# The prologue of a chunked-attention layer: normalisation per tile, copies on ScalarE, and the second block's turn moved in among the key projections

## The diff under test

- The inverse deviation of block 0 is computed for each tile as its statistics come, and VectorE normalises tile t-1 after the statistics of tile t. `x` tile 0 is loaded by SyncE's queue, ahead of the constants.
- ScalarE, not VectorE, copies block 0's turned tiles out, and the turns alternate between two banks (`TB`, `AVB`). ScalarE loads its tables for the logarithm and for gelu with one-element activations ahead of their use.
- Block 0's feature-major x lies in `q_fm[1]` (`xn_first`), which block 1's queries fill later. So `xn_fm` is free, and block 1 is normalised, turned and copied out while block 0's last four key projections run.
- Block 1's first query projection now stands ahead of block 0's value means and of step 0's scores.

```diff
     for st in range(4):
-        fill(("xnt", st), TB)
+        fill(("xnt", st), AVB if st % 2 else TB)
...
+    xn_first = q_fm[1]
...
+    def xn_of(i):
+        return xn_fm if i else xn_first
+    def turned(t):
+        cols = xn_of(t // 4)[:].rearrange("p (ec f) -> p ec f", ec=8)
+        b = bank[("xnt", t)][0]
+        return cols[:, :, t % 4 * 128:t % 4 * 128 + 128], b
...
+            sp.dma_start(out=x_tile(0), in_=x_h[0:128, :]).then_inc(d_x[0], 16)
             sp.dma_start(out=ident_b[:], in_=identb_c.ap()).then_inc(d_cst, 16)
...
-            for t in range(4):
+            for t in range(1, 4):
...
                         qk(i + 1, 0)
-                    if n:
-                        scores(n)
-                        scores2(n)
+                    if n == 0:
+                        value_means(0)
+                    scores(n)
+                    scores2(n)
...
             for j in range(16):
                 qk(0, j)
+                if j >= 12 and nsc > 1:
+                    xn_turn(j - 8)
             for s in range(8):
                 value(0, s)
-            value_means(0)
-            scores(0)
-            scores2(0)
-            if nsc > 1:
-                for t in range(4, 8):
-                    xn_turn(t)
...
-            for t in range(4):
+            ln_stats(0)
+            for t in range(1, 4):
                 ln_stats(t)
+                ln_apply(t - 1)
+            ln_apply(3)
             ve.wait_ge(d_cst, 48)
             after_own(ve.tensor_scalar(bq_eff[:], bq_f, 0.125, None, ALU.mult))
-            normed(0)
...
                 for t in range(4, 8):
                     ln_stats(t)
+                normed(4)
             k_means(0)
             for s in range(8):
                 v_out(0, s)
             vm_add(0)
-            maxima(0)
-            shift2(0)
-            if nsc > 1:
-                normed(4)
...
+            def inverse_std_of(t):
+                ac.wait_ge(v_stat, t + 1)
+                ac.activation(rstd[:, t:t + 1], mv[:, 2 * t + 1:2 * t + 2], AF.Ln,
+                              bias=eps[:]).then_inc(s_own, 1)
+                ac.wait_ge(s_own, t + 1)
+                ac.activation(rstd[:, t:t + 1], rstd[:, t:t + 1], AF.Exp,
+                              scale=-0.5).then_inc(s_rstd, 1)
+            def xnt_out(t):
+                ac.wait_ge(*full_of(("xnt", t)))
+                cols, b = turned(t)
+                ac.activation(cols, bf(b).rearrange("p (a b) -> p a b", a=8),
+                              AF.Copy).then_inc(read[b], 1)
+            ac.wait_ge(v_eps, 1)
+            ac.activation(warm[:], eps[:], AF.Ln)
+            inverse_std_of(0)
+            inverse_std_of(1)
+            xnt_out(0)
+            inverse_std_of(2)
+            xnt_out(1)
+            inverse_std_of(3)
+            xnt_out(2)
+            xnt_out(3)
+            ac.activation(warm[:], eps[:], AF.Gelu_apprx_tanh)
             ac.wait_ge(d_cst, 48)
             gelu(0)
             for j in range(16):
                 qk_out(0, j)
-            if nsc > 1:
-                inverse_std(1)
+                if j == 9 and nsc > 1:
+                    inverse_std(1)
```

More of the change, by code:

```diff
@@ L72, in attention @@
                 fill(("qk", i + 1, 0))
-            if n:
-                score_fills(n)
+            if n == 0:
+                fill(("vm", 0), AVB)
+            score_fills(n)
             if more and s:
@@ L96, in bank_table @@
         fill(("qk", 0, j))
+        if j >= 12 and nsc > 1:
+            fill(("xnt", j - 8), AVB if j % 2 else TB)
     for s in range(8):
         fill(("v", 0, s))
-    fill(("vm", 0), AVB)
-    score_fills(0)
-    if nsc > 1:
-        for st in range(4):
-            fill(("xnt", 4 + st), TB)
     for i in range(nsc):
@@ L175, in build_nc @@
     eps = sb("eps", [128, 1], F32)
+    warm = sb("warm", [128, 1], F32)
     ksum = sb("ksum", [128, 32], F32)
@@ L199, in build_nc @@
     v_bv, v_bob = sem("v_bv"), sem("v_bob")
+    v_eps = sem("v_eps")
     v_stat, v_xn, v_km, v_max, v_rz, v_rz2, v_own = (
@@ L372, in xn_turn @@
                 for ec in range(8):
-                    mm = pe.transpose(bf(TB)[:, ec * 128:(ec + 1) * 128],
+                    mm = pe.transpose(bf(turned(t)[1])[:, ec * 128:(ec + 1) * 128],
                                       xn_tm[:, (t % 2) * 1024 + ec * 128:
                                             (t % 2) * 1024 + ec * 128 + 128], ident_b[:])
-                mm.then_inc(full[TB], 1)
+                mm.then_inc(full_of(key)[0], 1)
             def low_rank(i, rc):
@@ L382, in low_rank @@
                     mm = pe.matmul(out[:], U1[:, (rc * 8 + dc) * 128:(rc * 8 + dc + 1) * 128],
-                                   xn_fm[:, dc * 512:(dc + 1) * 512],
+                                   xn_of(i)[:, dc * 512:(dc + 1) * 512],
                                    start=(dc == 0), stop=(dc == 7))
@@ L394, in qk @@
                     mm = pe.matmul(out[:], w[:, (fc * 8 + ec) * 128:(fc * 8 + ec + 1) * 128],
-                                   xn_fm[:, ec * 512:(ec + 1) * 512],
+                                   xn_of(i)[:, ec * 512:(ec + 1) * 512],
                                    start=(ec == 0), stop=(ec == 7))
@@ L405, in value @@
                 for ec in range(8):
-                    mm = pe.matmul(out[:], xn_fm[:, ec * 512 + st * 128:ec * 512 + st * 128 + 128],
+                    mm = pe.matmul(out[:],
+                                   xn_of(i)[:, ec * 512 + st * 128:ec * 512 + st * 128 + 128],
                                    wv[:, (half * 8 + ec) * 512:(half * 8 + ec + 1) * 512],
@@ L555, in attention @@
                         if i == 0:
-                            pe.wait_ge(*read_of(("xnt", 7)))
+                            for t in range(6, 8):
+                                pe.wait_ge(*read_of(("xnt", t)))
                         else:
@@ L585, in _ @@
             pe.wait_ge(d_u1, 16)
-            pe.wait_ge(*read_of(("xnt", 3)))
+            for t in range(2, 4):
+                pe.wait_ge(*read_of(("xnt", t)))
             for rc in range(2):
@@ L621, in ln_stats @@
                 st6 = bns[:, 12 * (t % 2):12 * (t % 2) + 12]
-                if t < 8:
+                if t == 0 or t >= 8:
+                    ve.wait_ge(d_x[t % XR], 16 * max(1, t // XR - (t % XR > 0)))
+                elif t == 4:
+                    ve.wait_ge(d_xp[0], 16)
+                else:
                     ve.wait_ge(d_xp[t % XR], 16 * (t // XR + 1))
-                else:
-                    ve.wait_ge(d_x[t % XR], 16 * (t // XR - 1))
                 if st == 0 and t:
@@ L633, in ln_apply @@
                 st, sl = t % 4, t % 2
-                ve.wait_ge(s_rstd, t // 4 + 1)
+                ve.wait_ge(s_rstd, t // 4 + 4 if t >= 4 else t + 1)
                 if t >= 10:
@@ L641, in ln_apply, with normed @@
                                  ALU.subtract, ALU.mult).then_inc(v_xn, 1)
+            def normed(t):
+                for u in range(t, t + 4):
+                    ln_apply(u)
+                    if u > t:
+                        xnt_out(u - 1)
+                xnt_out(t + 3)
             def xnt_out(t):
-                st = t % 4
                 ve.wait_ge(*full_of(("xnt", t)))
[L646 to L659, removed]
+                cols, b = turned(t)
+                ve.tensor_copy(cols, bf(b).rearrange("p (a b) -> p a b", a=8)).then_inc(read[b], 1)
             def p_out(i, rc):
@@ L749, in bias_row_out @@
                                         ALU.add).then_inc(read[b], 1)
+            ve.memset(eps[:], 1e-5).then_inc(v_eps, 1)
             ve.memset(km_bd[:], 0.0)
@@ L754, in _ @@
                 ve.memset(A2[j], 0.0)
-            ve.memset(eps[:], 1e-5)
-            for t in range(4):
+            ln_stats(0)
+            for t in range(1, 4):
                 ln_stats(t)
+                ln_apply(t - 1)
+            ln_apply(3)
             ve.wait_ge(d_cst, 48)
             after_own(ve.tensor_scalar(bq_eff[:], bq_f, 0.125, None, ALU.mult))
-            normed(0)
             for rc in range(2):
@@ L796, in _ @@
                     n = 8 * i + s
-                    if n:
-                        maxima(n)
-                        shift2(n)
+                    maxima(n)
+                    shift2(n)
                     inverses(n)
@@ L867, in inverse_std @@
                 ac.activation(rstd[:], var, AF.Ln, bias=eps[:]).then_inc(s_own, 1)
-                ac.wait_ge(s_own, i + 1)
+                ac.wait_ge(s_own, i + 4)
                 ac.activation(rstd[:], rstd[:], AF.Exp, scale=-0.5).then_inc(s_rstd, 1)
-            inverse_std(0)
+            def inverse_std_of(t):
[7 more added lines that the diff above has]
+                ac.wait_ge(*full_of(("xnt", t)))
+                cols, b = turned(t)
+                ac.activation(cols, bf(b).rearrange("p (a b) -> p a b", a=8),
[11 more added lines that the diff above has]
```

(5 more changed lines are left out.)

## What the kernel has to compute

```python
xn = layernorm(x)                                   # x: 8192 x 1024 per core, no scale or shift
q, k, v = xn @ wq.T + bq, xn @ wk.T + bk, xn @ wv.T + bv      # 16 heads of 64, 64 chunks of 128
intra = softmax(q k^T / 8) v                        # within each chunk
inter = softmax(causal(q kmeans^T / 8)) vmeans      # kmeans, vmeans: means of k, v over each chunk
attn  = (intra + inter) @ wo.T + bo
ffn   = (gelu((xn @ U1) @ V1 + b1) @ U2) @ V2 + b2  # rank 256, width 4096
out   = x + attn + ffn
```

## Baseline

| what | before |
|---|---|
| time, median of 3 runs | 1714.79 us (1714.63 to 1715.61) |
| the profiled execution: its time | 1715.39 us |
| the profiled execution: its span (slowest of 8 cores) | 1713.7 us (others from 1709.6) |
| TensorE, VectorE, ScalarE, GpSimd busy | 95%, 53%, 56%, 28% |
| TensorE's mean granted clock, by core | 0.984 to 0.988 |
| DMA engines' busy share, 10 us to 100 us | 0.98 to 1.04 |
| wv's first half landed (wait of SyncE's queue for it ends) | 79.8 us |
| wo's two halves: longest from issue to landing | 71.6 us, issued at 29.7 and 36.0 |

### One profiled run, no edit

One profiled execution on the slowest core, in us unless ns is written; L12 is line 12 of the kernel. 1 busy time (PEld: TensorE's weight loads), 2 busy tenths in 40 slices (PEclk: granted clock), 3 DMA queues, 4 the chain that ended last, 5 costly groups with the idle time before them and its releaser, 6 DMA issues.

```text
span 1713.7 us, 32839 instructions; the slowest of 8 cores (1709.6 to 1713.7 us)
## 1 busy us (share of the span) xinstructions
PE 1636.2 (95%) x9936; PEld 771.3 (45%) x9936; DVE 900.3 (53%) x1699; ACT 959.5 (56%) x3009; POOL 478.3 (28%) x346
## 2 busy tenths in 40 slices
PE   4989999999999999999999999999999999999955
PEld 2434444444444444444444444444444444444422
DVE  3146445463554646466464646646465564746544
ACT  2514555655556555655656565565656556566553
POOL 2004223222222322222332322223133232323333
PEclk9989999999999999999999999999999999999978
DMA  9972625435352433625244362533436243342414
GB/s 184 184 171 63 139 71 110 121 86 145 60 142 75 109 120 79 159 59 135 81 104 125 72 166 41 135 99 96 124 80 167 38 110 118 71 110 60 114 28 108
DMA packets 290391, 182.58 MB, mean 107 GB/s; under 512 B 263600, under 2 KB 263600, under 8 KB 288688
## 3 DMA queue, kind: packets, MB, share of 16 engines
q1 hardware_dynamic: 287056, 162.66, 38.3%
q0 software_dynamic: 3168, 17.83, 5.6%
HBM read 95.51 MB, written 33.55 MB: 75 GB/s over the span
## 4 chain that ended last, share of the span: by engine, by line
PE 81%; ACT 7%; DVE 5%; issue 3%; DMA 2%; POOL 1%; DVEq 0%; POOLq 0%; ACTq 0%; SPq 0%
PE B L394 21%; PE B L521 13%; PE B L533 13%; PE B L491 11%; PE B L406 9%; ACT Ex L850 5%; PE B L495 3%; PE B L474 2%; PE B L382 2%; PE B L436 2%; DVE negm L703 2%; PE B L467 2%; DMA AT<-Ex 1%; PE B L453 1%; ACT L850 1%
## 5 line engine op out<-in xcount | busy, mean ns | idle before, releaser
L850 ACT ACTIVATE Ex<-B,negm 128x128 bf16<-128x128 f32 x1024 | 364.4, 382 | 408.3 <-DVE negm L703 408.1
L340 POOL TENSOR_TENSOR Ex<-Ex,rz 128x1024 bf16<-128x1024 bf16 x128 | 242.6, 1896 | 906.7 <-DVE rz L724 901.9
L830 ACT ACTIVATE H_rot<-B,small 128x512 bf16<-128x512 f32 x512 | 347.6, 687 | 175.3 <-PE B L521 174.5
L521 PE MATMUL B<-P_fm,V 128*128 128x512 bf16 x1024 | 299.6, 379 | 1.1 <-DVE P_fm L665 1.1
L533 PE MATMUL B<-H_rot,U 128*128 128x512 bf16 x1024 | 296.7, 379 | 0.9 <-ACT H_rot L830 0.9
L491 PE MATMUL B<-wo,attn 128*128 128x512 bf16 x1024 | 246.5, 384 | 7.7 <-DVE E L715 4.6
L406 PE MATMUL B<-wv,xn_fm 128*128 128x512 bf16 x1024 | 240.8, 379 | 0.0
L394 PE MATMUL B<-xn_fm,wq 128*128 128x512 bf16 x1024 | 236.0, 382 | 3.4 <-ACT q_fm L837 1.9
L394 PE MATMUL B<-xn_fm,wk 128*128 128x512 bf16 x1024 | 230.9, 379 | 0.0
L352 POOL TENSOR_TENSOR out_st<-out_st,bob 128x1024 f32<-128x1024 f32 x64 | 149.6, 2349 | 285.9 <-DMA out_st<-L_attn_hidden_states 282.1
L850 ACT ACTIVATION_READ_ACCUMULATOR Ex<-B,negm 128x1 f32 x1024 | 225.9, 221 | 0.0
(11 more groups left out here) (64 smaller groups left out, 1507.0 us busy)
## 6 DMA issues: line engine op xcount, KB each, us to landing
out_st<-L_attn_hidden_states SPq DMA_DIRECT2D x64, 512.0 KB, 4.2
out<-out_st SPq DMA_DIRECT2D x64, 512.0 KB, 3.3
x_ring<-L_attn_hidden_states SPq DMA_DIRECT2D x56, 512.0 KB, 8.1
x_ring<-L_attn_hidden_states POOLq DMA_DIRECT2D x8, 512.0 KB, 17.5
V<-L_ffn_V POOLq DMA_DIRECT2D x2, 1024.0 KB, 24.7
U<-L_ffn_U POOLq DMA_DIRECT2D x2, 1024.0 KB, 30.2
wq<-L_attn_wq POOLq DMA_DIRECT2D x2, 1024.0 KB, 33.0
wk<-L_attn_wk POOLq DMA_DIRECT2D x2, 1024.0 KB, 44.5
```

The source lines that it names most:

```text
L340: gp.tensor_tensor(e, e, rz1[:, 8 * (n % 2):8 * (n % 2) + 8].unsqueeze(2) .to_broadcast([128, 8, 128]), ALU.mult).then_inc(p_norm, 1)
L521: mm = pe.matmul(out[:], V1[:, (g * 2 + rc) * 128:(g * 2 + rc + 1) * 128], P_fm[:, rc * 512:(rc + 1) * 512], start=(rc == 0), stop=(rc == 1))
L830: ac.activation(H_rot[:, (g % 4) * 512:(g % 4) * 512 + 512], B[b][:], AF.Gelu_apprx_tanh, bias=b1_f[:, g:g + 1]).then_inc(read[b], 1)
L850: ex = ac.activation(Ex[n % 2][:, (4 * r + p) * 128:(4 * r + p + 1) * 128], B[S_EVEN + r][:, p * 128:(p + 1) * 128], AF.Exp, bias=negm[:, ...
```

## A guess before measuring

The prediction took TensorE, busy 95% of the span, to bound the kernel. About 6.8 us from the opening, less 0.5 to 1, and 12 from the middle made about 18 us: 1697 us, range 1693 to 1704.

## Timing with the edit

New time over old: 0.9911, so faster.

| | before | after |
|---|---|---|
| time, median of 4 runs each | 1714.91 us | 1699.89 us (1698.23 to 1700.74) |
| ratio, 95% interval | | 0.9911 (0.9893 to 0.9928) |
| profiled execution: spans of the eight cores | 1709.6 to 1713.7 us | 1691.8 to 1698.2 us |
| mean of the eight spans | 1711.6 us | 1695.3 us |
| granted clock, by core | 0.984 to 0.988 | 0.987 to 0.990 |

The kernel became 15.0 us faster, 18 were forecast. The cores now lie 6.4 us apart instead of 4.1, and the slowest counts.

The account below looks back on a forecast made before the run.

Parts of the forecast that it names:

- TensorE bounds the end, one for one: Whole kernel: TensorE is busy 95% of the span, so reaching the steady part sooner comes off the end one for one.
- The middle gains 12 us: From block 0's last value matmul to block 1's first: 19.9 us before, 8 us after, so 12 gained.
- The opening gains 6.8 us: Before the first gelu: 5.5 us from earlier low-rank matmuls, plus a 1.28 us table load off the path.
- The DMA engines are full, so take off 0.5 to 1 us: Opening: weights come no sooner, wq's first half has about 1 us slack left, so 0.5 to 1 us is deducted.
- The clock should not fall: Middle: TensorE's granted clock, 0.50 there before while partly idle, should not fall after the change.
- The strongest rival: Long steady part: granted clock falls from 0.987 to about 0.97, costing some 28 us, for 1725 us; chance of slower 0.03.
- The total, 1697 us: Whole kernel: opening and middle together save about 18 us, giving 1697 us, range 1693 to 1704.

## Looking back

### Why the prediction was right, and what it missed

**The cause of the outcome.** The change has two parts: the opening, in which block 0 is normalised and turned, and the middle, in which block 1's turn moves in among block 0's key projections. TensorE reaches block 1's first value matmul 19.5 us earlier in the mean of the cores (103.2 us, before 122.7) and loses about 4 of them in the next step. Of the gain, 12 to 13 us come from the middle and 7 to 8 from the opening: with the middle's change alone the kernel took 1702.8 us against 1715.4, and with both parts and the x loads of block 2 cut to a sixteenth of their bytes 1694.6 against 1714.6, which is 20.0 us. With those loads whole, the change as it is, 1699.9: 15.0 us. The difference of 5 us is a wait of 1.2 to 5.2 us on six of eight cores for the first DMA transpose of the attention weights (`Ex` to `AT`), and the half clock behind it. In the mean of all eight the wait is 2.6 us, and 1.4 more are lost behind it; the rest is that the cores lie further apart, and the slowest counts.

**TensorE bounds the end, one for one: right.** The slowest core's TensorE is busy 96% of the span, and what a core has won at block 1's first gelu it keeps: from there to the end the cores take 1521.5 to 1524.0 us, before 1522.7 to 1524.2. Cores 5 and 3 are 7.3 us apart at that gelu (168.7 and 176.0) and 6.4 at the end.

**The middle gains 12 us: right.** With the opening as before, the kernel took 1702.8 us against 1715.4. Turning block 1 among the key projections costs TensorE four turns of 0.61 us, and the projections that took 6.48 us at a granted clock of 0.50 take 3.6 at 1.00.

**The opening gains 6.8 us: right in kind, too small.** The first gelu came 8.1 us earlier in the mean of the cores. The low-rank matmuls were put at 21.5 us and started at 19.29: the fourth tile's statistics began at 12.65 us and waited for no load, which had ended at 14.3 before, and a copy of 1024 columns on ScalarE took 1.02 us, near the estimated 1.1.

**The DMA engines are full, so take off 0.5 to 1 us: the step that failed.** Only the weights were counted. They did cost little in the change as it is: a wait for the first half of U2 on five cores, 0.5 us in the mean of all eight, and 0.6 and 0.2 us for wv on two. What was left out are four loads of x that wait for block 1's normalisation. The change brings that normalisation forward, so the loads go out at 81 us instead of 109 to 114. They then need 32 to 35 us to land on the slowest core where they needed 5 to 6. Most of that they spend behind weights, biases and residual tiles, for cut to a sixteenth they still need 26 to 27 on the slowest core; their own bytes put the last landing off from 109.6 to 115.0 us in the mean. The first transpose, 28 us later on the same queue, stands behind them: 9.7 us to landing on the slowest core, 3.8 with the loads cut down. The trace of before had shown the 30.0 us that SyncE waited to issue them, but the prediction did not speak of those loads.

The Trainium skill, page "DMA: Bandwidth & Descriptors", section "Queues, rings and completion order", says that on each DMA engine the descriptors of a queue are consumed in ring order. The trace agrees: the transpose landed late only where loads issued ahead of it on its queue were still on their way, and then 1.4 to 1.6 us after the last of them on every core. Whether it is the place in the queue that holds it up or the engines' load alone isn't settled here: from 110 to 118 us the slowest core's DMA engines moved nothing but SyncE's own queue, so the two fall together, and the same loads on another queue were not tried.

**The clock should not fall: wrong on the cores that wait longest.** On the five cores that stood 2.5 to 5.2 us the granted clock fell to 0.50 within 2 us of the wait's end and stayed there for 3.4 to 6.8 us; on the three others, which stood 0 to 1.2 us, and on all eight with the x loads cut, it stayed at 1.00 until the end of the steady part. The strongest rival, a lower clock in the long steady part, did not come: from 125 to 1620 us it was 1.00 on every core, before and after, and the mean over the span went from 0.986 to 0.989.

**The total, 1697 us for 1699.9, came near by two misses of opposite sign, and that is luck:** an opening gain set 1.3 us too low, and 5 us of collision between the x loads and the transpose instead of 0.5 to 1.

**The opening is worth less than it looks.** It adds 8.1 us at its own place, but beside the new middle it is worth only 2.4 us at the end (a gain of 15.0 us with it, from 1714.9 to 1699.9, and of 12.6 without it, from 1715.4 to 1702.8), since with the later start the x loads have landed, or nearly, when the transpose is issued. With the middle of before it is worth 4.7 us (1710.7 against 1715.4): there TensorE reaches the values before wv's second half has landed and waits 2.1 us in the mean. In both cases the prologue's transfers take part of it back; on the slowest core of either kernel they keep the DMA engines' busy share at 0.94 or more from 100 to 110 us.

**Moving the loads was no cure.** With the loads of x issued just behind the first transpose they held up the second, which landed 9 to 11 us after its issue on every core, and the kernel took 1697.9 us, not to be told from the change as it is.

### What to carry to other kernels

When a change lets an engine free buffers sooner, list the transfers that wait for those buffers: they will be issued sooner too, and in a stretch where the DMA engines are full they can stand ahead of short transfers that are on the critical path. A gain at the front of a prologue that loads at full rate should be followed to the last transfer of the prologue, not only to the next weight. Where a load is in the way, shrinking it to a few columns in a test showed its price here (5 us), which moving it did not.

### What was not expected of the hardware

A 128 by 1536 bf16 transpose by DMA landed 3.8 us after its issue where no load was left ahead of it, and up to 10.2 us behind 2 MB of loads. Its issue itself took 5.67 us on SyncE on core 3, where it landed late, and 1.58 on core 5, where it did not. The cores differ in this: with one and the same program the four loads took 27.3 us to land on core 5 and 33.8 on core 3 in one execution. Both cores began block 1's values within 0.2 us of each other (103.2 and 103.4), and one then waited 4.7 us and the other not at all, so that the change widened the distance between the fastest and the slowest core from 4.1 to 6.4 us. It is no fixed trait of a core's number: in another run core 5 was the slowest.
